# A gate by tanh of half the argument, SiLU of all convolutions in one ScalarE step, and new engine orders

## What was changed

The gate of the feed-forward parts becomes `Tanh` of half the argument on ScalarE, and the DVE step becomes (tanh + 1) times the other half of the up product, with the factor of two and new scales of the split (`FS` in place of `XS` and `HS`) taken up by `DOWN`. The SiLU of the convolutions of units 0 and 1 becomes one `Silu` on ScalarE in place, as that of units 2 and 3 was, and its multiply on GpSimd is gone. The orders of all engines are new. Of them: on GpSimd the masks `make.3` to `make.5` and `bmask.0` to `bmask.2` stand at the front or just behind `pow.F.0`; on ScalarE all `decays` stand ahead of the SiLUs of units 2 and 3, and `dmat` behind them.

```diff
--- before.py
+++ after.py
@@ -45,8 +45,8 @@
 DT0 = 2 * D_SSM + 2 * STATE
 LN_EPS, RMS_EPS, Q_EPS = 1e-5, 1e-5, 1e-8
 XS = 2.0 ** 11
-HS = 2.0 ** -4
-DOWN = 0.5 / (XS * HS)
+FS = 2.0 ** 6
+DOWN = 0.5 / (2.0 * FS)
 A_MAX = 120.0
 WI_TOP = 2.0 ** 15
 WI_TINY = 1e-30
...
     "tensor": parsed("""
-        wsum.0 wsum.1 keep.0 T.0.0 T.0.1 keep.1 keep.2 wsum.2 up.0.0 up.0.1 up.0.2 T.1.0 up.0.3 T.1.1 up.0.4
-        up.0.5 down.0.0 down.0.1 up.1.0 down.0.2 wnorm.0.0 up.1.1 down.0.3 down.0.4 up.1.2 down.0.5 T.2.0 T.2.1
...
+        keep.0 wsum.0 wsum.1 T.0.0 T.0.1 keep.1 keep.2 up.0.0 wsum.2 up.0.1 up.0.2 up.0.3 T.1.0 T.1.1 up.0.4
+        up.0.5 down.0.0 down.0.1 down.0.2 up.1.0 wnorm.0.0 down.0.3 up.1.1 T.2.0 down.0.4 down.0.5 up.1.2 up.1.3
...
     "vector": parsed("""
-        stats.F.0 aggr.F.0 var.F.0 thr.0 quant.0 thr.1 quant.1 xlo.0.0 xlo.0.1 stats.F.1 aggr.F.1 var.F.1 thr.2
-        hid.0.0 hid.0.1 quant.2 stats.F.2 hid.0.2 hid.0.3 aggr.F.2 var.F.2 hid.0.4 hid.0.5 stats.F.3 aggr.F.3
...
+        thr.0 stats.F.0 aggr.F.0 var.F.0 quant.0 thr.1 quant.1 xlo.0.0 xlo.0.1 stats.F.1 aggr.F.1 var.F.1 thr.2
+        hid.0.0 hid.0.1 quant.2 hid.0.2 hid.0.3 stats.F.2 aggr.F.2 hid.0.4 var.F.2 stats.F.3 aggr.F.3 hid.0.5
...
     "scalar": parsed("""
-        hhi.3.1 csig.0.3 t.1.0 sig.3.3 t.1.1 seg.0.0 dt.1.0 csig.0.4 sig.3.4 hhi.3.2 hhi.3.3 sig.3.5 c.1.0
-        hhi.3.4 c.1.1 dts.1.2 dts.1.3 dts.1.4 hhi.3.5 c.1.2 csig.1.0 dts.1.5 dts.1.6 dts.1.7 csig.1.1 c.1.3
-        B.0.0 apply.M.2 c.1.4 csig.1.2 t.2.0 t.2.1 apply.M.3 csig.1.3 t.3.0 csig.1.4 t.3.1 seg.1.0 dmat dt.2.0
-        dt.3.0 c.2.0 dts.3.2 c.2.1 dts.3.3 dts.3.4 dts.3.5 dts.3.6 c.2.2 dts.3.7 dts.2.2 c.2.3 dts.2.3 dts.2.4
-        B.1.0 dts.2.5 csig.2.0 dts.2.6 csig.2.1 dts.2.7 c.2.4 c.3.0 stack.0 csig.2.2 csig.2.3 decays.0 decays.1
-        decays.2 decays.3 c.3.1 c.3.2 decays.4 decays.5 c.3.3 decays.6 decays.7 decays.8 decays.9 c.3.4
-        decays.10 decays.11 decays.12 decays.13 seg.2.0 decays.14 decays.15 csig.2.4 z.3.0 csig.3.0 csig.3.1
...
-        apply.F.6 sig.4.3 sig.4.4 xhi.5.1 hhi.4.3 hhi.4.4 sig.4.5 sig.5.0 hhi.4.5 sig.5.1 hhi.5.0 sig.5.2
-        hhi.5.1 hhi.5.2 sig.5.3 sig.5.4 hhi.5.3 hhi.5.4 sig.5.5
...
+        silu.0.0 silu.0.1 silu.0.2 sig.2.4 sig.2.5 c.0.4 hhi.2.4 hhi.2.5 apply.M.1 sig.3.0 silu.0.3 sig.3.1
+        t.1.0 t.1.1 seg.0.0 hhi.3.0 dt.1.0 hhi.3.1 dts.1.2 dts.1.3 sig.3.2 sig.3.3 dts.1.4 dts.1.5 c.1.0 hhi.3.2
+        hhi.3.3 c.1.1 sig.3.4 sig.3.5 dts.1.6 dts.1.7 hhi.3.4 c.1.2 hhi.3.5 apply.M.2 silu.0.4 silu.1.0 silu.1.1
+        c.1.3 B.0.0 silu.1.2 c.1.4 t.2.0 t.2.1 apply.M.3 silu.1.3 t.3.0 t.3.1 silu.1.4 seg.1.0 dt.3.0 dt.2.0
+        dts.3.2 dts.3.3 dts.3.4 dts.3.5 dts.3.6 dts.3.7 dts.2.2 c.2.0 dts.2.3 dts.2.4 B.1.0 dts.2.5 c.2.1
+        dts.2.6 dts.2.7 z.3.0 c.2.2 c.2.3 decays.0 decays.1 stack.0 decays.2 decays.3 c.2.4 c.3.0 decays.4
+        decays.5 c.3.1 decays.6 decays.7 c.3.2 decays.8 decays.9 c.3.3 decays.10 decays.11 decays.12 decays.13
+        decays.14 decays.15 c.3.4 c.3.5 decays.16 decays.17 seg.2.0 decays.18 decays.19 silu.2.0 silu.2.1
+        silu.2.2 silu.2.3 silu.2.4 z.3.1 silu.3.0 silu.3.1 silu.3.2 silu.3.3 silu.3.4 silu.3.5 B.2.0 dmat btok.0
+        z.3.2 xb.0 btok.1 xb.1 gt.0 sqr.0 btok.2 xb.2 gt.1 sqr.1 xb.3 z.3.3 btok.3 apply.F.4 gt.2 sqr.2 xhi.4.0
+        xhi.4.1 sqr.3 sig.4.0 gt.3 sig.4.1 hhi.4.0 apply.F.5 hhi.4.1 sig.4.2 xhi.5.0 hhi.4.2 sig.4.3 apply.F.6
+        sig.4.4 hhi.4.3 xhi.5.1 sig.4.5 hhi.4.4 hhi.4.5 sig.5.0 sig.5.1 hhi.5.0 sig.5.2 hhi.5.1 hhi.5.2 sig.5.3
+        sig.5.4 hhi.5.3 hhi.5.4 sig.5.5
...
     "gpsimd": parsed("""
-        make.0 make.1 make.2 pow.F.0 pow.F.1 wimup hlo.0.0 hlo.0.1 xlo.1.0 hlo.0.2 xlo.1.1 hlo.0.3 pow.F.2 clear
-        hlo.0.4 wiscale hlo.0.5 pow.F.3 hlo.1.0 make.3 hlo.1.1 xlo.2.0 hlo.1.2 xlo.2.1 pow.M.0 hlo.1.3 hlo.1.4
-        hlo.1.5 xnlo.0.0 xnlo.0.1 hlo.2.0 dts.0.0 dts.0.1 xlo.3.0 hlo.2.1 hlo.2.2 xlo.3.1 hlo.2.3 make.4
-        silu.0.0 silu.0.1 hlo.2.4 pow.M.1 make.5 dts.0.14 hlo.2.5 silu.0.2 hlo.3.0 dts.0.17 silu.0.3 xnlo.1.0
-        xnlo.1.1 hlo.3.1 bmask.0 hlo.3.2 dts.1.0 hlo.3.3 dts.1.1 hlo.3.4 bmask.1 hlo.3.5 silu.0.4 silu.1.0
-        pow.M.2 silu.1.1 pow.M.3 silu.1.2 dts.1.14 xnlo.2.0 xnlo.2.1 dts.1.17 silu.1.3 bmask.2 bmask.3 dts.2.0
-        silu.1.4 dts.2.1 dts.2.14 decay.1 dts.2.17 decay.2 xw.0 xu.0 sd.0 xu.1 sum.0 xw.1 sd.1 xu.2 sum.1 xw.2
...
+        make.0 make.1 make.2 make.3 make.4 make.5 bmask.0 pow.F.0 bmask.1 bmask.2 pow.F.1 wimup hlo.0.0 hlo.0.1
+        hlo.0.2 xlo.1.0 xlo.1.1 pow.F.2 hlo.0.3 clear hlo.0.4 hlo.0.5 wiscale pow.F.3 hlo.1.0 hlo.1.1 pow.M.0
+        xlo.2.0 xlo.2.1 hlo.1.2 hlo.1.3 hlo.1.4 xnlo.0.0 hlo.1.5 xnlo.0.1 bmask.3 dts.0.0 dts.0.1 xlo.3.0
+        hlo.2.0 hlo.2.1 pow.M.1 xlo.3.1 hlo.2.2 hlo.2.3 hlo.2.4 hlo.2.5 dts.0.14 dts.0.17 xnlo.1.0 xnlo.1.1
+        dts.1.0 dts.1.1 pow.M.2 hlo.3.0 hlo.3.1 hlo.3.2 hlo.3.3 hlo.3.4 hlo.3.5 pow.M.3 dts.1.14 xnlo.2.0
+        xnlo.2.1 dts.1.17 dts.2.0 dts.2.1 dts.2.14 decay.1 dts.2.17 decay.2 xu.0 xw.0 xu.1 sd.0 sum.0 xw.1 xu.2
...
@@ -196,9 +196,6 @@
 def conv_at(u, n):
 
     return u * LCT + n
-
-
-ONE_STEP = PRE - 1
 
 
 def macaron_program(nc, x_in, live_in, W_in, conv_w, conv_b, A_log, D_w, dt_bias, norm_w, W_out, mup,
@@ -314,7 +311,6 @@
 
 
 
-        csig = [g[:].rearrange("p q n -> p (q n)"), g2[:].rearrange("p q n -> p (q n)")]
         ldec = sb("ldec", [P, TILES + 1, HEADS])
         wtok = sb("wtok", [P, TILES, HEADS])
         lxw = [M[:].rearrange("p h i -> p (h i)")[:, t * D_SSM:(t + 1) * D_SSM] for t in range(TILES)]
@@ -372,8 +368,7 @@
         dtc, a_ready = [sem(f"dt_chain{o}") for o in range(2)], sem("a_ready")
         cinit_r, seam_r = sem("conv_begun"), [sem(f"seam_step{n}") for n in range(CT)]
         conv_step = [sem(f"conv_step{i}") for i in range(2)]
-        csig_r, silu_l = sem("conv_sigmoid_ready"), sem("xBC_ready")
-        silu_a = sem("late_xBC_ready")
+        silu_a = sem("xBC_ready")
         wtok_r, lS_r = sem("token_weights_ready"), sem("light_S_decayed")
         seg_full, seg_read = sem("seg_bank_full"), sem("seg_bank_read")
 
@@ -600,12 +595,12 @@
         def act_split_last(act, i):
             act.wait_ge(tt_r, i + 1)
             nc.scalar.activation(xsplit[LAST_PASS][0][:, :, i * P:(i + 1) * P], turned_tile(i), ACT.Copy,
-                                 scale=XS).then_inc(xhi_ready, 1)
+                                 scale=FS).then_inc(xhi_ready, 1)
 
         def dve_split_last(dve, i):
             dve.wait_ge(xhi_ready, KH * LAST_PASS + i + 1)
             high, low = [part[:, :, i * P:(i + 1) * P] for part in xsplit[LAST_PASS]]
-            nc.vector.scalar_tensor_tensor(out=low, in0=turned_tile(i), scalar=XS, in1=high, op0=ALU.mult,
+            nc.vector.scalar_tensor_tensor(out=low, in0=turned_tile(i), scalar=FS, in1=high, op0=ALU.mult,
                                            op1=ALU.subtract).then_inc(xlo_last, 1)
 
         def act_split_x(act, f, k):
@@ -616,12 +611,12 @@
             front_wait(act, ("T", f, k))
             nc.scalar.activation(xsplit[f][0][:, k, 0:pass_tokens(f)],
                                  front(("T", f, k))[:, 0:pass_tokens(f)], ACT.Copy,
-                                 scale=XS).then_inc(xhi_ready, 1)
+                                 scale=FS).then_inc(xhi_ready, 1)
             if f in POOL_F:
 
                 if f != POOL_F[0]:
                     act.wait_ge(xlo_r, KH * (POOL_F.index(f) - 1) + k + 1)
-                front_kept(nc.scalar.activation(xdt[k][:], front(("T", f, k))[:], ACT.Copy, scale=XS), ("T", f, k))
+                front_kept(nc.scalar.activation(xdt[k][:], front(("T", f, k))[:], ACT.Copy, scale=FS), ("T", f, k))
 
         def pool_split_x(pool, f, k):
             front_read_wait(pool, ("T", f, k))
@@ -634,7 +629,7 @@
             n = pass_tokens(f)
             dve.wait_ge(xhi_ready, KH * f + k + 1)
             ins = nc.vector.scalar_tensor_tensor(out=xsplit[f][1][:, k, 0:n], in0=front(("T", f, k))[:, 0:n],
-                                                 scalar=XS, in1=xsplit[f][0][:, k, 0:n],
+                                                 scalar=FS, in1=xsplit[f][0][:, k, 0:n],
                                                  op0=ALU.mult, op1=ALU.subtract)
             front_kept(ins, ("T", f, k))
 
@@ -648,7 +643,7 @@
             n, w, banks = rows(m), pass_tokens(f), up_banks(f, m)
             src = banks[0] if m < CH - 1 else banks[0][LAST:2 * LAST, :]
             dst = sig[f // SPLIT][m % 2][0:n, 0:w]
-            nc.scalar.activation(dst, src, ACT.Sigmoid, scale=1.0 / XS).then_inc(sig_ready, 1)
+            nc.scalar.activation(dst, src, ACT.Tanh, scale=0.5 / FS).then_inc(sig_ready, 1)
 
         def dve_hid(dve, f, m):
             dve.wait_ge(sig_ready, CH * f + m + 1)
@@ -657,8 +652,8 @@
             n, w, banks = rows(m), pass_tokens(f), up_banks(f, m)
             src = banks[1] if m < CH - 1 else banks[0][0:LAST, :]
```

(56 more changed lines are left out.)

49 lines of the change are left out of this document (19 added, 30 removed).

## What the kernel has to compute

```python
def step(state, inp):                      # mixer: scan over tokens
    x_t, B_t, C_t, dA_t, dt_t = inp
    state = state * dA_t[..., None, None] + (dt_t[..., None] * x_t)[..., None] * B_t[:, :, None, None, :]
    y_t = jnp.einsum('bghps,bgs->bghp', state, C_t)
    return (state, y_t)

# mixer, ahead of the scan
proj = hidden_states @ W_in * mup_vector
z, xBC, dt = jnp.split(proj, [D_SSM, D_SSM + CONV_DIM], axis=-1)
xp = jnp.pad(xBC, ((0, 0), (K - 1, 0), (0, 0)))
xBC = jax.nn.silu(conv_b + sum((conv_w[:, k] * xp[:, k:k + L] for k in range(K))))
dt = jax.nn.softplus(dt + dt_bias)
dA = jnp.exp(dt * (-jnp.exp(A_log)))
# behind it
g = (y + D * x) * jax.nn.silu(z)
out = (g * jax.lax.rsqrt(jnp.mean(jnp.square(g), -1, keepdims=True) + EPS) * norm_w) @ W_out

# feed-forward; the weights are quantized to -1, 0, 1
def ffn(x, w1, w2, w3):
    x1 = _bitlinear(x, w1)
    x2 = _bitlinear(x, w2)
    hidden = jax.nn.sigmoid(x1) * x2
    return _bitlinear(hidden, w3)

x = x + 0.5 * ffn(_layernorm(x), w1, w2, w3)
x = x + mixer(_layernorm(x))
x = x + 0.5 * ffn(_layernorm(x), w1, w2, w3)
```

## The kernel as it stood

| | |
|---|---|
| time, median of 3 | 234.01 us (233.56 to 234.36) |
| span of the profiled execution, slowest core | 231.8 us (cores 229.9 to 231.8) |
| PE busy | 196.0 us (85%) |
| PE weight loads busy | 124.8 us (54%) |
| DVE busy | 176.9 us (76%) |
| ACT busy | 177.9 us (77%) |
| POOL busy | 142.7 us (62%) |
| PE in the chain that ended last | 60%; issue 11%, DVE 10%, POOL 6%, ACT 6%, DMA 5% |

### One profiled run, no edit

The page is one execution under the profiler, slowest core; times in us unless marked ns, Lnnn a source line. Parts: engine busy times, 40 slices in busy tenths (PEclk is TensorE's granted clock), DMA queues, the critical chain, the costliest instruction groups (busy, mean ns, idle before and its releaser), DMA issues.

```text
span 231.8 us, 6105 instructions; the slowest of 8 cores (229.9 to 231.8 us)
## 1 busy us (share of the span) xinstructions
PE 196.0 (85%) x1889; PEld 124.8 (54%) x1889; DVE 176.9 (76%) x417; ACT 177.9 (77%) x356; POOL 142.7 (62%) x167
## 2 busy tenths in 40 slices
...
DMA packets 9456, 7.47 MB, mean 32 GB/s; under 512 B 4752, under 2 KB 8528, under 8 KB 9424
## 3 DMA queue, kind: packets, MB, share of 16 engines
...
...
## 4 chain that ended last, share of the span: by engine, by line
PE 60%; issue 11%; DVE 10%; POOL 6%; ACT 6%; DMA 5%; SPq 0%; DVEq 0%; ACTq 0%; POOLq 0%
PE bank L537 17%; PE bank L571 9%; DMA dec<-w2T_in 5%; PE bank L724 3%; PE bank L1182 3%; PE bank L1081 3%; PE bank L701 3%; PE bank L1219 2%; PE bank L715 2%; POOL shared L675 2%; PE bank L1159 2%; DVE xc_light L1006 2%; PE bank L1149 2%; PE bank L580 2%; PE bank L1196 2%
## 5 line engine op out<-in xcount | busy, mean ns | idle before, releaser
L537 PE MATMUL bank<-shared,w12T 128*128 128x512 f16 x176 | 41.4, 379 | 1.5 <-DVE shared L660 1.4
L1006 DVE SCALAR_TENSOR_TENSOR xc_light<-bank,cw,xc_light 128x509 f32<-128x509 f32 (+2 forms) x45 | 33.5, 745 | 0.5 <-issue 0.2
L675 POOL TENSOR_TENSOR shared<-shared 128x512 f16<-128x512 f32 (+1 forms) x24 | 28.6, 1195 | 4.4 <-ACT shared L669 4.3
L724 PE MATMUL bank<-xnT,wi 128*128 128x512 f16 x126 | 29.8, 379 | 1.7 <-DVE seam L979 1.6
L537 PEld LDWEIGHTS bank<-shared,w12T 128*128 128x128 f16 x176 | 16.8, 98 | 19.3 <-issue 2.4
L571 PE MATMUL bank<-w3T,shared 128*128 128x256 f16 (+1 forms) x192 | 24.0, 272 | 0.2 <-POOL shared L675 0.2
L660 DVE SCALAR_TENSOR_TENSOR shared<-bank,shared 128x512 f32<-128x512 f32 (+1 forms) x24 | 16.4, 684 | 7.9 <-ACT shared L651 5.6
L571 PEld LDWEIGHTS bank<-w3T,shared 128*128 128x128 f16 (+1 forms) x192 | 18.4, 97 | 6.4 <-issue 1.5
L1237 ACT ACTIVATE XB<-xdt 32x128 f32<-32x128 f32 x64 | 19.6, 307 | 2.3 <-PE bank L1182 1.6
L724 PEld LDWEIGHTS bank<-xnT,wi 128*128 128x128 f16 x126 | 11.9, 98 | 14.4 <-issue 3.1
L487 POOL TENSOR_TENSOR rstdF<-vepsF,mhalf 128x4 f32<-128x4 f32 (+2 forms) x7 | 6.2, 886 | 20.3 <-DVE vepsF L478 20.3
...
## 6 DMA issues: line engine op xcount, KB each, us to landing
...
zs<-mup_in SPq DMA_DIRECT2D x1, 256.0 KB, 12.6
```

Of the source, the lines that this page charges most:

```text
L537: ins = nc.tensor.matmul(dst[0:n, :], w12T[:, k, col:col + n], xsplit[f][j][:, k, 0:pass_tokens(f)], start=(k == 0 and j == 0), stop=(k == ...
L675: nc.gpsimd.tensor_tensor(low, src, high, ALU.subtract).then_inc(hlo_ready, 1)
L724: ins = nc.tensor.matmul(dst[:], wi16[jw][:, k, col:col + P], xnT[:, jx, k, :], start=(i == 0), stop=(i == len(PRODUCTS) - 1))
L1006: ins = nc.vector.scalar_tensor_tensor(out=dst[:, shift:], in0=src[:, 0:UNIT - shift], scalar=cw[:, n, tap:tap + 1], in1=dst[:, shift:], o ...
```

## Timing with the edit

The kernel now needs 1.8% more time.

| | before | after |
|---|---|---|
| time, median of 4 | 233.78 us (233.36 to 234.36) | 238.13 us (236.70 to 240.01) |
| ratio to before, 95% interval | 1 | 1.0177 (1.0111 to 1.0242) |
| spans of the cores in the profiled execution | 229.9 to 231.8 us | 233.7 to 238.4 us |

The kernel became 1.8% slower; 229.2 us was predicted, with a range up to 234.0 us. In the profiled execution the cores also lie further apart: one is at 238.4 us, the other seven within 1.2 us of each other. Four lines of the page after, in order: the span; busy time of each engine; the TensorE clock in 40 slices; the chain that ended last.

The account below looks back on a forecast made before the run. The prediction held no engine full over the whole stage, with POOL deciding some gaps and DVE nearly full behind them. From 234.0 us it took 3.5 for POOL's lighter load and 1.3 for one table load: 229.2 us, range 224.5 to 234.0.

Parts of the forecast that it names:

- The preamble I hold neutral: At the start, masks moved to POOL's front, about 7.3 us, just fit its idle 7.02 us: no gain or loss.
- About 7 us leave the chain ... I take 3.5 us: Multiplies and masks leaving POOL's waits free about 7 us; DVE's idle time from 60 to 100 us lets 3.5 be kept.
- The other side that the prediction named, 235.5 us: Masks delay the first normalisation 2 us, two more reloads on ACT cost some 3 us; slower by over 0.3%: 0.13.
- SiLU steps between feed-forward gates still cost loads: On ACT, SiLUs between gates still force table loads, so nothing was counted for reloads after Exp.
- That it could follow Exp: At the feed-forward gate, if Tanh shares Exp's table, the first of the gate's two loads goes; no time counted.
- The one load of 1.3 us ahead of the token tiles: On ACT, all decays before the late SiLUs need one table load instead of two, saving 1.3 us.

## Looking back

### Why the prediction was wrong

The prediction was 229.2 us: 3.5 us from taking the ten SiLU multiplies off POOL, 1.3 us from one table load less, and nothing for the start. The kernel took 238.13 us, 1.8% more than before.

**Main cause.** The new orders of the engines cost the time, in two places; the new arithmetic accounts for little of it. With the new arithmetic in the old orders the kernel took 234.21 us (ratio to before 1.0038). Added to that kernel, the new end order alone gave 237.35 us, 1.3% more, and the new start alone 236.65 us, 0.9% more. With the arithmetic's 0.4% that makes 2.6%; the whole change measured 1.8%, so the rest of the orders gives back about 0.9%, if the parts add up.

*The end.* TensorE's turn of the first tile of the last feed-forward part stood ahead of the scan product of the last token tile, and its input, a normalisation by ACT, waited for a power on POOL. That power took 2.55 us where it had taken 0.70, with DVE's product of 128x2048 elements (`M`) now beside it. TensorE idled 2.00 and 1.15 us, and the stretch between the sums of token tiles 2 and 3 took 13.0 us instead of 8.3, on a core at full clock. Six of the eight cores then fell below full clock for some us; on the slowest that stretch took 14.9 us. With the two turns moved back on TensorE alone the kernel took 236.20 us, 0.7% less (interval 0 to 1.5%), and all cores kept full clock from 200 to 212 us. That this power is stretched by DVE is read from the pairing (2.55 us beside the product in three kernels, 0.70 us without it before and with the old end order put into the change); the product was not moved alone. The Trainium skill, GPSIMD Engine Reference, section "1. Specifications", has GpSimd share its SBUF interfaces with VectorE, with contention where a DVE instruction has two SBUF inputs, which this product has. By that rule the price depends on what stands beside it: 0.70 to 2.55 us for the power, and 1.26 to 3.31 us for a multiply in the run with the old end order.

*The start.* The threshold of the first weight was put ahead of the first statistics on DVE, so the statistics wait for that weight, not for x alone. It lands between 5.6 and 8.6 us, by core, and the slowest core pays: with the new arithmetic in the old orders and that one step moved, the kernel took 236.23 us, 0.7% more than without the move. The block mask that now runs beside the quantizing of the second weight took 3.55 us instead of 2.69, and the quantizing 3.50 instead of 1.68; what this adds wasn't separated from noise (236.65 us with the whole new start, 236.23 with the threshold alone).

**The steps.**

"The preamble I hold neutral", nothing for the start, failed. The step looked at POOL's idle 7.02 us alone, and there it was right: masks and fills did fit, and POOL still waited 3.39 us for its first power on the slowest core. It missed the first line of DVE's order in the diff, which decides what the first statistics wait for.

"About 7 us leave the chain ... I take 3.5 us", the gain from POOL's lighter load, failed. With the new arithmetic in the old orders, the stretch between the feed-forward results of units 1 and 2 became 1.4 us shorter on seven cores (25.8 to 24.4 us) and 0.5 us on the eighth, and the stretch from the result of unit 3 to the token tiles 1.3 us longer on all eight (56.6 to 57.8 us), so nothing was left. Neither came from a wait for POOL: DVE had one, of 0.7 us, in both kernels. The chain of waits named POOL because it ran there. What did change was the length of small DVE steps beside POOL: one of 128x256 elements took 0.77 us instead of 2.00 without the multiply beside it, and a pair took 2.1 us instead of 0.8, with POOL's block mask now beside them. That the neighbour sets these lengths is read from the pairing, on all eight cores. The 3.5 us were read from the idle time of DVE without asking in each gap who ended it.

The end of the program was not weighed at all, though the change rewrote it: a term put at nothing without a reason. The largest loss is there. The other side that the prediction named, 235.5 us, had the masks overrun and two more reloads; neither happened. The first normalisation was late, as it said, but for the threshold and not for the masks: the first statistics started at 9.4 to 10.8 us before, by core, and at 11.1 to 13.9 us after.

"SiLU steps between feed-forward gates still cost loads", so nothing for reloads, was wrong to the good side. Tanh ran behind Exp and also behind Silu without a load, and there are 8 loads instead of 14. That it could follow Exp is what the Trainium skill, ScalarE: Activation LUTs, section "Table sets: the hidden batching unit", lists, and the trace agrees. The gain is small while ACT is not what sets the time: in the old orders, with 12 loads, the kernel won nothing.

The one load of 1.3 us ahead of the token tiles did fall away, as predicted; the last decay ended at 156.5 us, before at 169.0 us. The stretch from the tiles' first step to tile 1 took 28.2 us instead of 30.3. That this comes from the load was not isolated.

**What stays open.** The middle, from the first gate to tile 1, is 3.9 us shorter in the change (167.1 us, against 171.0 before and 171.1 with the arithmetic alone), and which moves do it was not tried. Undoing the end order in the change made it slower (239.06 us), with the product `M` beside another POOL step, and undoing the start did too (246.34 us), with block masks put where TensorE then waited 7.31 us. So each loss is shown by adding it to the old orders, and by taking it away only for the turns on TensorE. Of the 4.7 us between tiles 2 and 3, 1.7 went with the turns; the rest, with `z.3.3` of 1.46 us now in this stage and the product beside the power, was not divided.
